# Second layer of an audio tower: the first feed-forward output tile and the query/key products trade slots on TensorE

**Profile.** One profiled execution on the slowest core, in us unless ns is written; L12 is line 12 of the kernel. 1 busy time (PEld: TensorE's weight loads), 2 busy tenths in 40 slices (PEclk: granted clock), 3 DMA queues, 4 the chain that ended last, 5 costly groups with the idle time before them and its releaser, 6 DMA issues. The chain is left out here.

```text
span 2816.6 us, 61887 instructions
## 1 busy us (share of the span) xinstructions
PE 2417.3 (86%) x16840; PEld 1548.0 (55%) x16841; DVE 1995.3 (71%) x5613; ACT 1378.2 (49%) x2800; POOL 1374.3 (49%) x2193
## 2 busy tenths in 40 slices
PE   4699999999999967999900179999999999999998
PEld 3578887878888745777600024444444444444444
DVE  4678888888888732333358478888888888888883
ACT  2333333333433312444323147676666667676664
POOL 1466767777676744666657423333333333333321
PEclk9899999999999988999955579999999999999999
DMA  4354343443334324555468222222222222222210
GB/s 141 96 135 105 96 102 103 100 105 101 105 96 102 92 72 128 136 129 137 120 213 279 90 74 75 76 76 74 73 76 76 74 77 73 77 77 77 76 50 18
DMA packets 389597, 280.49 MB, mean 100 GB/s; under 512 B 205248, under 2 KB 350688, under 8 KB 389408
## 3 DMA queue, kind: packets, MB, share of 16 engines
q1 hardware_dynamic: 363424, 238.63, 32.0%
q0 software_dynamic: 26112, 41.13, 4.5%
HBM read 105.46 MB, written 133.27 MB: 85 GB/s over the span
## 5 line engine op out<-in xcount | busy, mean ns | idle before, releaser
L2122 ACT ACTIVATE big<-ps,cst 128x384 int32<-128x384 f32 x1152 | 602.6, 577 | 220.5 <-PE ps L1933 218.1
L2230 DVE TENSOR_REDUCE negmax<-ps 128x1 f32<-128x384 f32 x1152 | 580.7, 545 | 139.8 <-PE ps L1911 135.4
L348 PE MATMUL ps<-ffx,wa_hi 128*128 128x384 f16 x1152 | 379.1, 330 | 7.5 <-DVE h L1165 5.2
L1947 PE MATMUL ps<-big 128*32 128x384 f32 x2304 | 246.8, 500 | 0.5 <-ACT big L2122 0.4
L938 ACT ACTIVATE silu<-ps 128x384 f32<-128x384 f32 x192 | 94.1, 490 | 264.1 <-PE ps L348 263.8
L810 PE MATMUL ps<-wdown,gu 128*128 128x192 f32 x1152 | 203.7, 328 | 1.8 <-DVE pos_odd L1136 1.1
L1454 DVE TENSOR_TENSOR gu<-ps,stacks 128x512 f32<-128x512 f32 x56 | 58.8, 1049 | 198.7 <-PE ps L1331 198.7
L348 PEld LDWEIGHTS ps<-ffx,wa_hi 128*128 128x128 f16 x1152 | 112.7, 98 | 147.6 <-issue 82.5
L810 PEld LDWEIGHTS ps<-wdown,gu 128*128 128x128 f32 x1152 | 189.8, 191 | 2.4 <-issue 1.2
L348 PE MATMUL ps<-ffx,wb_hi 128*128 128x384 f16 x576 | 188.8, 328 | 0.0
L348 PE MATMUL ps<-ffx,wb_lo 128*128 128x384 f16 x576 | 188.8, 328 | 0.0
(11 more groups left out here) (356 smaller groups left out, 6277.2 us busy)
## 6 DMA issues: line engine op xcount, KB each, us to landing
big<-routed_y_scratch SPq DMA_DIRECT2D x32, 576.0 KB, 5.0
h_scratch<-h SPq DMA_DIRECT2D x48, 288.0 KB, 4.7
x16a_scratch<-xh SPq DMA_DIRECT2D x32, 288.0 KB, 2.3
h2r<-h_scratch SPq DMA_DIRECT2D x32, 288.0 KB, 4.8
base_scratch<-h SPq DMA_DIRECT2D x32, 288.0 KB
big<-base_scratch SPq DMA_DIRECT2D x32, 288.0 KB, 3.0
h_even<-h_scratch SPq DMA_DIRECT2D x32, 288.0 KB, 2.7
parts_scratch<-decay SPq DMA_DIRECT2D x96, 96.0 KB, 1.8
```

The source lines that it names most:

```text
L348: last = nc.tensor.matmul(out_, w, a, start=i == 0, stop=i == len(terms) - 1)
L1947: last = nc.tensor.matmul(ct[k * 32:k * 32 + 32], v1[par_][m][:, at:at + 2 * DH], pT[(4 * s + k) % 12].bitcast(F32), start=m == 0, stop=m ...
L2122: nc.scalar.activation(pT[n % 12], T[n % 2], ACT.Relu, scale=LOG2E * BITS, bias=cst[:, K_QSC:K_QSC + 1]).then_inc(p_ready.sem, 1)
L2230: nc.vector.tensor_reduce(negmax[:, s % NT, h % 2, h // 2:h // 2 + 1], S[n % 2], AX.X, ALU.max, negate=True).then_inc(max_ready.sem, 1)
```

**Timings so far.**

| | before |
|---|---|
| time, median of 3 runs | 2822.33 us (2818.13 to 2822.34) |
| time of the profiled execution | 2818.38 us |
| its span in the trace | 2816.6 us |
| mean granted TensorE clock | 0.941 of full speed |
| busy: PE, DVE, ACT, POOL | 86%, 71%, 49%, 49% |

**Computes.**

```python
# per sequence, after a layer norm
xq = fake_quant_sym8(x)                      # one scale for the whole tensor
Q, K, V = xq @ Wq + bq, xq @ Wk + bk, xq @ Wv + bv        # 12 heads of 16
logits = einsum('bhnd,bhmd->bhnm', Q, K)
attn = integer_approx_softmax(logits)        # 2**floor(z) * (1 + z - floor(z)), normalised
h = h + (attn @ V) @ Wo + bo
# per token, after a layer norm
h = h + gelu(x @ in_weight.T + in_bias) @ out_weight      # 192 -> 768 -> 192
```

**Patch.** On TensorE, `ffn_out(e, 0)` moves from the slot `s` = 1, `k` = 3 to `s` = 0, `k` = 3 and from q0 to q1. The first query/key product moves from `s` = 0, `k` = 3 to `s` = 1, `k` = 1; the second from there to `s` = 1, `k` = 3, ahead of the third, which stays in that slot but goes to q0. ScalarE's copies and VectorE's addition follow, so that two `scale_full` stand in a row after `s` = 1, `k` = 3. The waits on the two banks are set to suit.

```diff
 # TensorE
                             if k == 3 and s == 0:
                                 if e is not None:
                                     pe.wait_ge(gelu_ready.sem, gelu_ready.nth(e, 6))
-                                if n2:
-                                    queries_keys(b + 2, par_, 0, q1)
+                                    ffn_out(e, 0, q1)
                             if k == 1 and s == 1 and n2:
-                                queries_keys(b + 2, par_, 1, q0)
-                            if k == 3 and s == 1:
-                                if n2:
-                                    pe.wait_ge(full_ready.sem, full_ready.nth(b + 2, 1))
-                                    queries_keys(b + 2, par_, 2, q1)
-                                    pe.wait_ge(full_ready.sem, full_ready.nth(b + 2, 2))
+                                queries_keys(b + 2, par_, 0, q0)
+                            if k == 3 and s == 1 and n2:
                                 if e is not None:
-                                    ffn_out(e, 0, q0)
+                                    pe.wait_ge(ho_ready.sem, ho_ready.nth(e, 1))
+                                queries_keys(b + 2, par_, 1, q1)
+                                pe.wait_ge(full_ready.sem, full_ready.nth(b + 2, 1))
+                                queries_keys(b + 2, par_, 2, q0)
                             if k == 1 and s == 2 and attn:
                                 if n2:
-                                    pe.wait_ge(full_ready.sem, full_ready.nth(b + 2, 3))
+                                    pe.wait_ge(full_ready.sem, full_ready.nth(b + 2, 2))
+                                elif e is not None:
+                                    pe.wait_ge(ho_ready.sem, ho_ready.nth(e, 1))
                                 maxima_rows(b, 1, q1)
                             if k == 3 and s == 2 and f is not None:
-                                if e is not None:
+                                if n2:
+                                    pe.wait_ge(full_ready.sem, full_ready.nth(b + 2, 3))
+                                elif e is not None:
                                     pe.wait_ge(ho_ready.sem, ho_ready.nth(e, 1))
                                 project_out(f, 0, 2, q0)
 # ScalarE
-                            if k == 3 and s == 0 and n2:
-                                scale_full(b + 2, 0, q1)
                             if k == 1 and s == 1 and n2:
-                                scale_full(b + 2, 1, q0)
+                                scale_full(b + 2, 0, q0)
                             if k == 3 and s == 1 and n2:
-                                scale_full(b + 2, 2, q1)
+                                scale_full(b + 2, 1, q1)
+                                scale_full(b + 2, 2, q0)
 # VectorE
-                            if k == 3 and s == 1 and e is not None:
-                                add_ffn(e, par_, 0, q0)
+                            if k == 3 and s == 0 and e is not None:
+                                add_ffn(e, par_, 0, q1)
```

**Estimate beforehand.** TensorE's work and its few waits were taken to set the second layer's step. Of at most 13 or 20 us, about half was given back, leaving 28 x 0.28 = 8 us: 2814 us, 2803 to 2827 in 8 cases of 10.

**Effect.** The kernel needs nearly the same time, 0.17% more.

The kernel takes 2825.73 us (median of 18 runs, 2822.3 to 2830.43) against 2821.48 us before (18 runs, 2818.13 to 2825.59): a ratio of 1.0017, 95% interval 1.0011 to 1.0024, so 3 to 7 us slower. The profiled execution took 2822.42 us, its span is 2820.6 us.

A forecast was written before the change was run, and what follows sets the result against it.

The forecast's parts named there:

- the 8 us: Middle steps of the second layer: output projection starts 0.25 to 0.3 us earlier per step, 28 x 0.28 = 8 us saved.
- The wait on ScalarE's copy: Second layer, first query/key product on TensorE: its 0.47 us wait per step for the transposed, quantised input's copy goes.
- The upper bound of 20 us: At most 28 x 0.47 = 13 us go, or 20 us with the output projection's 0.23 us wait for VectorE.
- these waits give back about half: New waits on ScalarE's run and GpSimd's context split take about half the gain, leaving 0.28 us in each of 28 steps.
- The two chains: ScalarE's copies and weights, near 4 us, ending about at the third shifted score; GpSimd's 2.4 us, ending just before the projection.
- the forecast's strongest case for the other side: ScalarE's burst or later context split holds TensorE 0.8 us or more; step loses 0.3 us, 2830 us; slower: chance 0.21.
- Only 28 steps were in the sum: Second layer: the gain counts only the 28 of 32 steps where both traded pieces exist.

**Why the prediction was wrong.**

The forecast was 2814 us, faster by some 8 us. The kernel became 4 us slower (ratio 1.0017, 1.0011 to 1.0024). The time lay inside the range of 2803 to 2827 us; the direction was wrong, and so was the account of the middle steps, which were to give the 8 us and gave 0.25.

**The wait on ScalarE's copy goes: right.** TensorE stood 0.47 us in each step before the first query/key product, and after the change no such wait is left. The upper bound of 20 us was too high: it counted the output projection's wait of 0.23 us in every step, while it stood in 10 of 20 (2.3 us in all), which makes about 16 us. The 8 us are 28 times 0.28 us, so this did not decide the direction. At the head of the third stretch TensorE is 0.74 us ahead of before.

**"I estimate that these waits give back about half": this step failed.** The forecast let the new waits on ScalarE's run of copies and on GpSimd's later split of the context take half of the gain, so that 0.28 us a step was left. They give back all of it. ScalarE has to make three copies of 0.67 us and four weights in a row after the first query/key product, since the long feed-forward tile that gave it room has moved ahead. TensorE loses 0.17, 0.41 and 0.29 us in the third stretch, 0.87 us, against 0.74 gained and 0.14 that come back at the projection. The 28 middle steps took 1007.0 us after 1007.3. The two chains had been named, and the forecast's strongest case for the other side had the size right (0.8 us or more of waiting at the head of each step, which was to lose 0.3 us a step); what it left out is that the tile's move gains 0.74 us up to there and not only the wait of 0.47, so that the middle step loses nothing.

**That both chains end at the same time was seen, but not what follows from it.** With ScalarE's second and third copy narrowed to 64 of 384 columns the 28 middle steps became 1.4 us shorter in all, because the projection then waited 0.47 us for the context; with the context split first on GpSimd they became 0.3 us shorter, because the scores still waited for ScalarE; with both edits they became 15.1 us shorter and the kernel took 2808.6 us. So two limits tie in the new order, and 0.54 us a step lies behind them. As the narrowed copies leave out work, and the old order was not run with these edits, it is not shown how much of that a complete kernel would keep.

**Only 28 steps were in the sum; the loss is in the others.** This is the main cause of the measured outcome: the changed order also runs in the first two and the last four steps, where no feed-forward tile or no query/key product is there to trade, and the forecast put nothing down for them. With the changed order in those six steps alone the kernel took 1.0014 of the time before (1.0005 to 1.0023); with it in the 28 middle steps alone 1.0005 (0.9996 to 1.0014). In the traces before and after, the first two steps took 63.8 and 65.4 us and the end from the last sequence's first score 59.9 and 61.6 us.

**The end's part is VectorE's order.** The addition of the feed-forward tile moved ahead of the context's multiplication in VectorE's list. In the last step nothing else hides it: VectorE stood 1.20 us for the tile, and the projection waited 2.56 us for the turned context instead of 1.12. With the addition behind the multiplication in the last four steps the wait was 1.12 us again and the end 60.2 us. The Trainium skill says of this in "PSUM — Partial Sum Buffer", section "Engine vs sequencer instructions", that VectorE's queue is strictly first in, first out; the trace agrees: the multiplication, whose operands had been there since 2789.97 us, ran at 2791.44, behind the addition.

**The beginning's part is measured, and not fully explained.** The first two steps took 63.8 and 64.0 us in the two traces with the old order there and 65.1 to 67.0 in the six with the new one. TensorE's clock goes along with this. From the first score on it stayed at its lower level (0.50) for 4.9 us before the change and for 6.4 us in the other trace with the old order there, and the first step took 27.5 and 28.2 us. In the six traces with the new order it stayed there for 7.4 to 9.1 us, and the first step took 28.5 to 29.1 us, no more than those two traces would give continued in a line (an estimate from two points). So the first step's loss goes with the clock's later rise. Whether the order delays the rise was not tried; after the change TensorE idles 0.62 us in that time ahead of a shifted score, for weights that ScalarE makes behind the 0.81 us copy:

```profile
...
1653.71 0.50 PE L1933 MATMUL ps<-stacks 64*128 64x384 f16 x1 [0.62 <-ACT big L2124]
...
```

At the same mean clock (0.95) the second step took 35.8 us with the old order and 36.1 (with two of ScalarE's copies narrowed) and 36.7 us with the new one.

**What stays open.** The parts seen in the traces sum to 1.6 + 1.7 - 0.25 - 0.44 = 2.6 us. Of the 4.0 us by which the two profiled spans differ, 1.4 lie ahead of the second layer, where the instructions are the same; with one trace of the kernel before, it is not shown whether that part is chance. The medians say 4.25 us, between 3 and 7; with the mean of the first two steps over the traces (66.1 against 63.9) the parts give about 3 us. How much of the beginning's loss is the order and how much the clock stays open too.

**What to carry to other kernels.**

A wait that a reordering removes is worth only the distance to the next limit: lay the whole new order of every engine out up to the point where the step joins the old one, and if two chains end there within some tenths of a microsecond, the move may gain nothing, as here, and only lifting both shows what lies behind them. A long piece of work on the engine that sets the pace is also cover for the others' copies; who moves it takes the cover along. And count the steps at the ends of a pipeline apart: an order made for the middle runs there too, where a piece that it trades is missing.

**What the hardware showed that was not expected.**

The granted clock fell in the thin end of the kernel, where few pieces are left to fill TensorE's waits, in some of the eight traces and not in others. It did so at two places. One is the start of the last sequence's first feed-forward product, ahead of which TensorE stands 1.5 us in all eight: there it fell in three, one of them with the old order. With the old order put back at the ends, the end matched that of before within 0.02 us up to the last sequence's first feed-forward product; TensorE had stood 1.52 us ahead of it for VectorE (1.51 us before the change), and then the clock was 0.67 in a stretch of 4 us, where it had been 1.00 before the change. This cost 1.5 us. The other place is right behind the output projection of the last sequence: where TensorE waited 2.56 us for it, the clock fell in three traces of five (0.60 to 0.69 in a stretch of 4 us); where it waited 1.12 us, in none of three. That fall goes with the new order in these traces and may be part of its price (1.0 us in the kernel with the new order at the ends alone); eight traces are too few to show it. With the context split first, where it fell at both places and three stretches had 0.69, 0.66 and 0.50, the end took 65.7 us against 61.6 after the change. "Trainium Architecture — The Big Picture" of the Trainium skill, in "What this means for kernel authors", says that TensorE runs at 1.2 or 2.4 GHz by its recent activity; the levels of 0.50 and 1.00 agree. Such falls, and a second layer whose start moves by up to 7 us, are why single runs can't tell a difference of 4 us, while the middle steps after the change take 36.0 us within 0.03, the last of them apart.

The windows of the kernel with the context split first, behind the projection and from the first feed-forward product on:

```profile
...
2796.00:2800.00 4.00, 3.55 (x14) 3.25 (x14) 2.19 (x10) 0.00 (x0) 1.11 (x2) 0.69 0.00 0
...
2804.00:2808.00 4.00, 2.93 (x10) 1.20 (x10) 0.65 (x2) 0.78 (x2) 0.00 (x0) 0.66 0.07 22
2808.00:2812.00 4.00, 3.47 (x11) 1.61 (x12) 0.00 (x0) 1.04 (x3) 0.00 (x0) 0.50 0.02 4
...
```
